# Sharing the copies of the transposed attention between ScalarE and VectorE in the last two batches of a graph network kernel

## The chip, the cores and the metric

One NeuronCore of one Trainium2 chip. The metric is device time in microseconds (us), the median of the timed runs.

## What is computed

32 graphs (batches) of 256 nodes with 256 features go through two layers, each with a layer norm and a ReLU in front and a residual sum behind. Layer 0 averages over neighbours, layer 1 is attention with 8 heads of 32 features whose scores are multiplied by the adjacency matrix before the softmax:

```python
    h = jnp.maximum(_layernorm(x, axis=-1), 0.0)
    x = x + _L0_gnn_ref(h, adj, L0_gnn_W)          # relu([h, adj @ h / deg] @ W.T)
    h = jnp.maximum(_layernorm(x, axis=-1), 0.0)
    x = x + _L1_gnn_ref(h, adj, adj, Wq, bq, Wk, bk, Wv, bv, Wo, bo, 256)
# inside _L1_gnn_ref, with q, k, v projected from h:
        scores = jnp.einsum('bhqd,bhkd->bhqk', q, k) * SCALE
        scores = scores * (adj_matrix + bond_matrix)[:, None, :, :]
        attn = jax.nn.softmax(scores, axis=-1)
        ctx = jnp.einsum('bhqk,bhkd->bhqd', attn, v)
        return jnp.einsum('bse,fe->bsf', ctx, Wo) + bo
```

## The kernel before

The kernel is a software pipeline over batches, with each engine's order written out by hand and every dependence a semaphore wait. An iteration of batch b has 8 steps, one per head, and in each step an engine does a fixed list of work for several heads and batches at different stages. This text writes "step 30.5" for step 5 of the iteration of batch 30, and "head 30.1" for head 1 of batch 30. Iterations up to 3 and from 28 on are unrolled; those between run in a loop. Projections, layer norms and layer 0 are made for batches up to four ahead of the iteration, so iterations 30 and 31 have hardly anything left but attention, and iterations 32 to 34 drain the pipeline.

The path of one head through the engines, in order:

- TensorE: `scores` of head g+1 in step g, into `ps_s` (two PSUM buffers).
- VectorE: `masked_scores` of head g+1 in step g (two halves, each with the row maximum, L632). It waits for the scores and for the exponentials of the head two before, since `masked` has two buffers.
- GpSimd: `negative_maxima` of head g in step g (`neg_max`, L793), behind `normalised_attention` of head g-2 on the same engine.
- ScalarE: `exponentials` of head g in step g (L504, two halves).
- VectorE: `inverse_sums` of head g, the last entry of step g (`inv_sum`, L642); it waits for the exponentials.
- GpSimd: `normalised_attention` of head g-2 in step g (`attn`, L803, two halves); it waits for `inv_sum` and for the transposes of the head two before, since `attn` has two buffers.
- TensorE: `attn_transposed` of head g-3 in step g, four 128x128 transposes into `ps_t[g % 2]`; it waits for `attn` and until the head two before has been copied out of the same buffer.
- ScalarE: `attn_copy` of head g-4 in step g (L514), from `ps_t` into `attn_t` in SBUF, the first entry of the step, ahead of the exponentials of head g.
- TensorE: `context` of the first four heads of the batch before in step 2, of the last four in step 4 (L362); it waits until these heads are copied.

Behind the context of a batch, ScalarE rounds it (`ctxt_hi`, L526, in step 4 of the next iteration, ahead of that step's exponentials), VectorE takes the rest (`ctxt_lo`, L734, in step 5, ahead of `inv_sum`), TensorE multiplies with the output weights (12 matmuls at L314, in step 0 of the iteration after, ahead of the transposes of that step), and VectorE adds the residual (`out_sb`, L660). GpSimd makes that residual in step 1 (`x1_biased`, L849). All engines take their instructions strictly in the order written.

Of the kernel before, what the change touches and what calls it, by code (L numbers as in the profile page):

```python
# [14 lines left out]
H = 8  # L15
D = F // H
G = P // D
# [28 lines left out]
def shifted(i, by):  # L46
    return (i[0], i[1] + by)


def wait_count(eng, sem, i, per=1, more=0):  # L50

    j, c = i
    fixed = per * c + more
    if isinstance(j, int):
        if fixed > 0:
            eng.wait_ge(sem, fixed)
    else:
        assert 2 * per * FIRST_PAIR + fixed > 0
        eng.wait_ge(sem, j * (2 * per) + fixed)
# [23 lines left out]
def build(nc, x, adjq, adjt, w0, wq, wk, wv, wo, bq, bk, bv, bo, out):  # L83
    B = x.shape[0]
    assert B % 2 == 0 and B >= 16 and N == 2 * P and F == 2 * P

    with ExitStack() as ctx:
# [6 lines left out]
        def sem(name):  # L94
            return ctx.enter_context(nc.semaphore(name))
# [43 lines left out]
        attn_t = sb("attn_t", [P, H, T, N])  # L139
# [5 lines left out]
        ps_t = [ps("ps_t0"), ps("ps_t1")]  # L145
# [20 lines left out]
        s_inv = sem("s_inv")  # L166
        s_attn = sem("s_attn")
        s_attn_t = sem("s_attn_t")
        s_attn_copied = sem("s_attn_copied")

        s_ctx_half, s_ctx = sem("s_ctx_half"), sem("s_ctx")
        s_ctx_hi, s_ctx_lo = sem("s_ctx_hi"), sem("s_ctx_lo")
# [23 lines left out]
        def there(i, by=0):  # L196

            return not isinstance(i[0], int) or 0 <= i[1] + by < B
# [4 lines left out]
        def head_there(i, g):  # L203

            return there(i, g // H)

        def run(eng, iteration):

# [97 lines left out]
        def _(pe):  # L306
# [39 lines left out]
            def attn_transposed(i, g):  # L346

                wait_count(pe, s_attn, i, H, g + 1)
                wait_count(pe, s_attn_copied, i, H, g - 1)
                transposed(ps_t[g % 2], attn[g % 2]).then_inc(s_attn_t, 1)  # L350

            def warm(count):
# [26 lines left out]
            def iteration(i):  # L379
                for g in range(H):  # L380
                    if head_there(i, g + 1):
                        scores(i, g + 1)
                    if g == 0 and there(i, -2):
                        m = shifted(i, -2)
# [6 lines left out]
                    if g == 1 and there(i, 3):  # L391
                        m = shifted(i, 3)
# [10 lines left out]
                    if g == 4 and there(i, -1):  # L403
                        m = shifted(i, -1)

                        wait_count(pe, s_attn_copied, m, H, H)
                        context(m, 1).then_inc(s_ctx, 1)
                    if g == 5 and there(i, 3):
                        m = shifted(i, 3)
# [9 lines left out]
                    if g == 7 and there(i, 2):  # L419
                        m = shifted(i, 2)  # L420
# [13 lines left out]
                    if g == 0 and there(i, 2):  # L434
                        m = shifted(i, 2)
# [8 lines left out]
                    if g == 1 and there(i, 1):  # L444
                        m = shifted(i, 1)
# [9 lines left out]
                    if g == 2 and there(i, -1):  # L455
                        m = shifted(i, -1)

                        wait_count(pe, s_attn_copied, m, H, G)
                        wait_count(pe, s_v_copied, m, 1, 1)
                        wait_count(pe, s_ctx_lo, m, 1, 0)  # L460
                        if at_start(m, 0):
                            pe.wait_ge(s_bias_copied, 1)
                        context(m, 0).then_inc(s_ctx_half, 1)
                    if g == 4 and there(i, 3):
                        m = shifted(i, 3)
# [9 lines left out]
                    if g == 4 and there(i, 2):  # L475
                        m = shifted(i, 2)
# [9 lines left out]
        def _(act):  # L486
# [29 lines left out]

            def iteration(i):
                for g in range(H):
                    if head_there(i, g - 4):
                        attn_copy(i, g - 4)  # L520
                    if g == 4 and there(i, -1):
                        m = shifted(i, -1)
# [4 lines left out]
                    if g == 4 and there(i, 1):  # L527
                        m = shifted(i, 1)
# [5 lines left out]
                    if g == 6 and there(i, 3):  # L534
                        m = shifted(i, 3)
# [8 lines left out]
                    if g == 7 and there(i, 2):  # L544
                        m = shifted(i, 2)
# [8 lines left out]
                    if g == 1 and there(i, 3):  # L554
                        m = shifted(i, 3)
# [5 lines left out]
                    if g == 4 and there(i, 3):  # L561
                        m = shifted(i, 3)
# [8 lines left out]
                    if g == 4 and there(i, 2):  # L571
                        m = shifted(i, 2)
# [5 lines left out]
                    if g == 6 and there(i, 2):  # L578
                        m = shifted(i, 2)
# [16 lines left out]
        def _(dve):  # L596
            v = nc.vector
# [19 lines left out]
            def normalised(dst, src, mv, rstd):  # L617
# [2 lines left out]
                                           ALU.subtract, ALU.mult)  # L620
                return last

            def masked_scores(i, g):

                p, m = g % 2, (i[1] + g // H) % 2
                wait_count(dve, s_scores, i, H, g + 1)
                wait_count(dve, s_exp, i, H, g - 1)
                if g % H == 0:
                    wait_dma(dve, s_mask, shifted(i, g // H))
                pass_waits(dve, s_passed)  # L630
                for t in range(T):
                    last = v.tensor_tensor_reduce(out=masked[p][:, t, :], in0=ps_s[p][:, t, :], in1=mask[m][:, t, :],  # L632
                                                  scale=1.0, scalar=LOWEST, op0=ALU.mult, op1=ALU.max,
                                                  accum_out=row_max[:, p, t:t + 1])
                last.then_inc(s_masked, 1)
# [14 lines left out]
            def iteration(i):  # L650
                for g in range(H):
                    if head_there(i, g + 1):
                        masked_scores(i, g + 1)
                    if g == 0 and there(i, -2):
                        m = shifted(i, -2)

                        wait_count(dve, s_out, m, 1, 1)
                        wait_count(dve, s_x1_biased, m, 1, 1)
                        wait_dma(dve, s_stored, shifted(m, -2))
                        v.tensor_tensor(out_sb[m[1] % 2][:, :, :], ps_front[0][:, :, :],  # L660
                                        x1_biased[m[1] % 2][:, :, :], ALU.add)\
                         .then_inc(s_added, 1)
                    if g == 0 and there(i, 2):
                        m = shifted(i, 2)
# [8 lines left out]
                    if g == 1 and there(i, 2):  # L673
                        m = shifted(i, 2)
# [231 lines left out]
```

## Time and profile before

| | |
|---|---|
| median of 3 runs | 635.02 us (634.85 to 635.38) |
| profiled execution, its own time | 633.49 us |
| span of its instructions | 631.6 us |
| busy: TensorE, VectorE, ScalarE, GpSimd | 608.5, 556.8, 542.3, 461.0 us |
| chain of work that ended last | TensorE 88%, VectorE 4%, ScalarE 3%, issue 3%, GpSimd 2% |
| granted TensorE clock | 1.00 of full speed |

Times in rows count from the start of the span. A row of the timeline has start, duration, engine, line of the kernel, operation, output and inputs, shapes and count; in brackets stands the idle time of the engine just before, and what ended it. Durations overlap a little, since an engine begins an instruction before the one ahead has drained: the step from one start to the next is what an instruction costs on a busy engine.

### The profile page before, as it was taken

What the parts mean: (1) busy time and instruction counts of PE and PEld (TensorE: products, weight loads), DVE (VectorE), ACT (ScalarE), POOL (GpSimd) and SP (SyncE); (2) the same over time, 40 slices, a digit from 0 to 9 for tenths busy, and PEclk for the clock granted to TensorE, in tenths of its full rate; (3) what the DMA queues carried; (4) which work ended last, traced back from release to release, by engine and by line L of the source; (5) the groups of instructions that cost most, each with busy time, mean ns of one, the idle gap of its engine ahead of it and who ended that gap; (6) DMA issues with size and microseconds to landing.
All of it is one profiled execution on the core that took longest, in us unless ns stands there. A gap on an engine that the chain in (4) does not pass through costs nothing.

```text
span 631.6 us, 21369 instructions
## 1 busy us (share of the span) xinstructions
PE 608.5 (96%) x5554; PEld 555.4 (88%) x5554; DVE 556.8 (88%) x2149; ACT 542.3 (86%) x1606; POOL 461.0 (73%) x1000
## 2 busy tenths in 40 slices
PE   7779999999999999999999999999999999999975
PEld 6778999999999999999999999999999999999764
DVE  5789999999998999999999999999999999998763
ACT  3349998989998898999888899988889988888995
POOL 3358778787778787777878777887877787876673
PEclk9999999999999999999999999999999999999999
DMA  5375565655666665566565555656555555654520
GB/s 183 89 197 142 155 168 149 184 134 148 154 158 166 158 165 132 148 164 163 149 175 152 135 145 166 169 147 173 152 135 155 158 166 158 177 151 117 127 75 35
DMA packets 50997, 94.30 MB, mean 149 GB/s; under 512 B 9233, under 2 KB 9234, under 8 KB 50962
## 3 DMA queue, kind: packets, MB, share of 16 engines
q1 hardware_dynamic: 50962, 93.89, 56.0%
q8 instruction: 15, 0.25, 0.2%
q14 instruction: 20, 0.16, 0.1%
HBM read 26.74 MB, written 8.39 MB: 56 GB/s over the span
## 4 chain that ended last, share of the span: by engine, by line
PE 88%; DVE 4%; issue 3%; ACT 3%; POOL 2%; POOLq 0%; DMA 0%; DVEq 0%; ACTq 0%; SPq 0%
PE ps_front L314 48%; PE ps_t L323 17%; PE ps_s L341 10%; PE ps_ctx L362 9%; PE ps_front L323 4%; ACT probs L504 2%; DVE masked L632 1%; POOL rstd L828 1%; DVE y L619 0%; DVE stats L603 0%; POOL attn L803 0%; DVE kq L763 0%; DVE l_sum L670 0%; ACT attn_t L514 0%; DVE out_sb L660 0%
## 5 line engine op out<-in xcount | busy, mean ns | idle before, releaser
L803 POOL TENSOR_SCALAR attn<-probs,inv_sum 128x256 f32<-128x256 f32 x512 | 255.8, 512 | 109.8 <-DVE inv_sum L642 41.8
L504 ACT ACTIVATE probs<-masked,neg_max 128x256 f32<-128x256 f32 x512 | 256.7, 507 | 52.9 <-POOL neg_max L793 51.5
L632 DVE CUSTOM_DVE_ANT_0 masked<-ps_s,mask 128x256 f32<-128x256 f32 x512 | 193.9, 416 | 24.3 <-PE ps_s L341 13.1
L323 PE MATMUL ps_t<-ident,attn 128*128 128x128 f32 x1024 | 155.8, 274 | 7.1 <-ACT attn_t L514 5.3
L514 ACT ACTIVATE attn_t<-ps_t 128x512 f32<-128x512 f32 x256 | 151.3, 591 | 0.5 <-PE ps_t L323 0.5
L323 PEld LDWEIGHTS ps_t<-ident,attn 128*128 128x128 f32 x1024 | 116.6, 140 | 21.9 <-issue 13.4
L341 PE MATMUL ps_s<-kq_stack 96*128 96x256 f32 x512 | 119.0, 314 | 0.0
L504 ACT ACTIVATION_READ_ACCUMULATOR probs<-masked,neg_max 128x1 f32 x512 | 99.9, 195 | 0.0
L341 PEld LDWEIGHTS ps_s<-kq_stack 96*128 96x128 f32 x512 | 77.7, 191 | 12.9 <-DVE row_max L632 12.3
L314 PE MATMUL ps_front<-w_hi,h1t_hi 128*128 128x256 f32 x256 | 74.6, 291 | 1.0 <-DVE h1t_lo L647 0.9
L314 PE MATMUL ps_front<-h2t_hi,w_hi 128*128 128x256 f32 x256 | 72.1, 281 | 1.7 <-DVE h2t_lo L728 1.7
L314 PE MATMUL ps_front<-h2t_lo,w_hi 128*128 128x256 f32 x256 | 71.7, 280 | 0.0
L314 PE MATMUL ps_front<-h2t_hi,w_lo 128*128 128x256 f32 x256 | 71.5, 279 | 0.0
L314 PE MATMUL ps_front<-w_hi,h1t_lo 128*128 128x256 f32 x256 | 71.5, 279 | 0.0
L314 PE MATMUL ps_front<-w_lo,h1t_hi 128*128 128x256 f32 x256 | 71.5, 279 | 0.0
L362 PE MATMUL ps_ctx<-attn_t,v_sb 128*32 128x256 f32 x1024 | 68.3, 385 | 0.9 <-ACT attn_t L514 0.9
L793 POOL TENSOR_SCALAR neg_max<-row_max 128x2 f32<-128x2 f32 x256 | 49.3, 193 | 12.9 <-DVE row_max L632 5.4
L314 PEld LDWEIGHTS ps_front<-h2t_hi,w_hi 128*128 128x128 f32 x256 | 48.1, 188 | 2.2 <-issue 1.7
L314 PEld LDWEIGHTS ps_front<-w_hi,h1t_hi 128*128 128x128 f32 x256 | 48.3, 189 | 1.6 <-DVE h1t_lo L647 1.0
L642 DVE RECIPROCAL inv_sum<-row_sum 128x2 f32<-128x2 f32 x256 | 39.1, 153 | 11.2 <-ACT probs L504 11.0
L314 PEld LDWEIGHTS ps_front<-h2t_lo,w_hi 128*128 128x128 f32 x256 | 48.2, 188 | 0.0
L314 PEld LDWEIGHTS ps_front<-w_lo,h1t_hi 128*128 128x128 f32 x256 | 48.2, 188 | 0.0
(75 smaller groups left out, 1519.0 us busy)
## 6 DMA issues: line engine op xcount, KB each, us to landing
kq_stack<-kq SPq DMA_DIRECT2D x384, 128.0 KB, 2.7
x_sb<-x SPq DMA_DIRECT2D x32, 256.0 KB, 2.8
adjt_sb<-adjt SPq DMA_DIRECT2D x32, 256.0 KB, 4.3
adjq_sb<-adjq SPq DMA_DIRECT2D x32, 256.0 KB, 2.9
mask<-adjq_sb SPq DMA_DIRECT2D x32, 256.0 KB, 2.3
out<-out_sb SPq DMA_DIRECT2D x32, 256.0 KB, 2.8
w_raw<-w SPq DMA_DIRECT2D x2, 256.0 KB, 3.5
w_raw<-wq SPq DMA_DIRECT2D x1, 256.0 KB, 5.4
```

What stands on the lines that cost most here:

```text
L314: last = mm(dst[:, o, :], stationary[a][:, first_s + c, o * P:o * P + P], moving[b][:, first_m + c, :], start=(c == 0 and n == 0), stop=(c ...
L323: last = nc.tensor.transpose(dst[:, f, t * P:t * P + P], src[:, t, f * P:f * P + P], ident[:, :])
L341: last = mm(ps_s[g % 2][:, t, :], kq_stack[p][:, j, 1, ft, t * P:t * P + P], kq_stack[p][:, j, 0, ft, :], start=True, stop=True)
L362: last = mm(ps_ctx[D * j:D * j + D, ft, :], v_sb[i[1] % 2][:, c, D * h:D * h + D], attn_t[:, h, c, :], start=(c == 0), stop=(c == T - 1))
L504: last = nc.scalar.activation(probs[p][:, t, :], masked[p][:, t, :], ACT.Exp, bias=neg_max[:, p, t:t + 1], scale=SCALE2, accum_out=row_sum ...
L514: nc.scalar.activation(attn_t[:, g % H, :, :], ps_t[g % 2][:, :, :], copy)\
L632: last = v.tensor_tensor_reduce(out=masked[p][:, t, :], in0=ps_s[p][:, t, :], in1=mask[m][:, t, :], scale=1.0, scalar=LOWEST, op0=ALU.mult ...
L642: v.reciprocal(inv_sum[:, p, :], row_sum[:, p, :]).then_inc(s_inv, 1)
L793: gp.tensor_scalar(neg_max[:, p, :], row_max[:, p, :], -SCALE2, 0.0, ALU.mult, ALU.add)\
L803: last = gp.tensor_scalar(attn[p][:, t, :], probs[p][:, t, :], inv_sum[:, p, t:t + 1], 0.0, ALU.mult, ALU.add)
L828: gp.tensor_tensor(rstd2[:, :], var2[:, :], minus_half[:, :], ALU.pow)\
```

## The change

In the last two batches, the copies of the odd heads out of `ps_t` go from ScalarE to VectorE: 8 of the 256 copies. On VectorE a copy of head g-4 stands in step g behind `masked_scores` of head g+1 and ahead of everything else in that step. It counts a semaphore of its own, `s_attn_copied_v`, so TensorE, where it waited for one count of copies, now waits for two. In the diff stand the helper functions, then three waits of TensorE, then ScalarE's step and VectorE's.

```diff
+        shared_from = H * (B - 2)
+        def copied_by_vector(i, g):
+            return isinstance(i[0], int) and H * i[1] + g >= shared_from and g % 2 == 1
+        def wait_copied(eng, i, count):
+            shared = H * i[1] + count - shared_from if isinstance(i[0], int) else 0
+            if shared <= 0:
+                wait_count(eng, s_attn_copied, i, H, count)
+            else:
+                eng.wait_ge(s_attn_copied, shared_from + (shared + 1) // 2)
+                if shared > 1:
+                    eng.wait_ge(s_attn_copied_v, shared // 2)
...
-                wait_count(pe, s_attn_copied, i, H, g - 1)
+                wait_copied(pe, i, g - 1)
...
-                        wait_count(pe, s_attn_copied, m, H, H)
+                        wait_copied(pe, m, H)
...
-                        wait_count(pe, s_attn_copied, m, H, G)
+                        wait_copied(pe, m, G)
...
-                    if head_there(i, g - 4):
+                    if head_there(i, g - 4) and not copied_by_vector(i, g - 4):
                         attn_copy(i, g - 4)
...
+            def attn_copy(i, g):
+                wait_count(dve, s_attn_t, i, H, g + 1)
+                used = shifted(i, g // H)
+                wait_count(dve, s_ctx if g % H >= G else s_ctx_half, used, 1, 0)
+                v.tensor_copy(attn_t[:, g % H, :, :], ps_t[g % 2][:, :, :]).then_inc(s_attn_copied_v, 1)
...
                     if head_there(i, g + 1):
                         masked_scores(i, g + 1)
+                    if head_there(i, g - 4) and copied_by_vector(i, g - 4):
+                        attn_copy(i, g - 4)
```

The order of the instructions at three places, from the programs as built. Lines behind the change are 16 to 25 higher in the changed file. On VectorE in step 30.5, from the `inv_sum` of head 30.4 to that of head 30.5, before:

```order
L642 RECIPROCAL inv_sum<-row_sum 128x2
L632 ISA masked,row_max<-ps_s,mask 128x256
L632 ISA row_max 128x1
L632 ISA masked,row_max<-ps_s,mask 128x256
L632 ISA row_max 128x1
L734 TENSOR_TENSOR ctxt_lo<-ps_ctx,ctxt_hi 128x512
L642 RECIPROCAL inv_sum<-row_sum 128x2
```

and with the change:

```order
L665 RECIPROCAL inv_sum<-row_sum 128x2
L655 ISA masked,row_max<-ps_s,mask 128x256
L655 ISA row_max 128x1
L655 ISA masked,row_max<-ps_s,mask 128x256
L655 ISA row_max 128x1
L644 COPY attn_t<-ps_t 128x512
L759 TENSOR_TENSOR ctxt_lo<-ps_ctx,ctxt_hi 128x512
L665 RECIPROCAL inv_sum<-row_sum 128x2
```

The copy of head 30.1 has come in between the masked scores and `ctxt_lo`. Step 31.5 reads the same way, with the copy of head 31.1. On ScalarE in steps 31.2 to 31.4, from the copy of head 30.6 to the exponentials of head 31.4, before:

```order
L514 ACTIVATE attn_t<-ps_t 128x512
L504 ACTIVATE probs,row_sum<-masked,neg_max 128x256 x2
L514 ACTIVATE attn_t<-ps_t 128x512
L504 ACTIVATE probs,row_sum<-masked,neg_max 128x256 x2
L514 ACTIVATE attn_t<-ps_t 128x512
L526 ACTIVATE ctxt_hi<-ps_ctx 128x512
L504 ACTIVATE probs,row_sum<-masked,neg_max 128x256 x2
```

and with the change (the last row joins the exponentials of heads 31.4 and 31.5):

```order
L530 ACTIVATE attn_t<-ps_t 128x512
L520 ACTIVATE probs,row_sum<-masked,neg_max 128x256 x4
L530 ACTIVATE attn_t<-ps_t 128x512
L542 ACTIVATE ctxt_hi<-ps_ctx 128x512
L520 ACTIVATE probs,row_sum<-masked,neg_max 128x256 x4
```

The copy of head 30.7, which stood right behind the exponentials of head 31.2, is gone from ScalarE; on VectorE it stands in step 31.3, behind the `inv_sum` of head 31.2 and the masked scores of head 31.4. On VectorE at the end, from the `inv_sum` of heads 31.6 and 31.7 on, before:

```order
L642 RECIPROCAL inv_sum<-row_sum 128x2 x2
L660 TENSOR_TENSOR out_sb<-ps_front,x_biased 128x512
L734 TENSOR_TENSOR ctxt_lo<-ps_ctx,ctxt_hi 128x512
L660 TENSOR_TENSOR out_sb<-ps_front,x_biased 128x512
L87 UNCONDITIONAL_BRANCH
```

and with the change:

```order
L665 RECIPROCAL inv_sum<-row_sum 128x2
L644 COPY attn_t<-ps_t 128x512
L665 RECIPROCAL inv_sum<-row_sum 128x2
L685 TENSOR_TENSOR out_sb<-ps_front,x_biased 128x512
L644 COPY attn_t<-ps_t 128x512 x2
L759 TENSOR_TENSOR ctxt_lo<-ps_ctx,ctxt_hi 128x512
L685 TENSOR_TENSOR out_sb<-ps_front,x_biased 128x512
```

The copy of head 31.3 now stands between the two inverse sums, and those of heads 31.5 and 31.7 behind `out_sb` of batch 30.

## Rows read from the trace of the kernel before

**Rows 1.** Busy time per stretch: stretch, length, then PE, PEld, DVE, ACT, POOL, clock, DMA.

```profile
600.00:610.00 10.00, 7.88 (x70) 6.43 (x67) 6.90 (x34) 10.00 (x34) 6.66 (x19) 1.00 0.36 91
610.00:620.00 10.00, 7.13 (x70) 5.17 (x71) 6.00 (x31) 9.26 (x32) 7.73 (x19) 1.00 0.08 29
```

**Rows 2.** Timeline of ScalarE: copy 30.2, exponentials 30.6, copy 30.3.

```profile
605.10 0.59 ACT L514 ACTIVATE attn_t<-ps_t 128x512 f32<-128x512 f32 x1
605.58 0.52 ACT L504 ACTIVATE probs<-masked,neg_max 128x256 f32<-128x256 f32 x1
...
606.57 0.60 ACT L514 ACTIVATE attn_t<-ps_t 128x512 f32<-128x512 f32 x1
```

**Rows 3.** Groups of VectorE by form: busy us, mean ns, idle before.

```profile
L678 DVE SCALAR_TENSOR_TENSOR x<-l_sum,x_sb 128x512 f32<-128x512 f32 x32 | 26.2, 820 | 0.8 <-POOL x_biased L849 0.2
...
L660 DVE TENSOR_TENSOR out_sb<-ps_front,x_biased 128x512 f32<-128x512 f32 x32 | 22.0, 686 | 1.8 <-PE ps_front L314 1.8
...
L697 DVE COPY bv_wide<-bv_sb 128x256 f32<-128x256 f32 x1 | 0.3, 281 | 0.0
```

**Rows 4.** Timeline of VectorE, steps 30.5 and 30.6 (masked 30.6 and 30.7).

```profile
603.97 0.42 DVE L632 CUSTOM_DVE_ANT_0 masked<-ps_s,mask 128x256 f32<-128x256 f32 x1
...
604.66 0.69 DVE L734 TENSOR_TENSOR ctxt_lo<-ps_ctx,ctxt_hi 128x512 fp32r<-128x512 f32 x1
605.26 0.15 DVE L642 RECIPROCAL inv_sum<-row_sum 128x2 f32<-128x2 f32 x1
...
606.13 0.08 DVE L632 DVE_READ_ACCUMULATOR2_ANT row_max<- 128x1 f32 x1
```

**Rows 5.** Timeline of TensorE: scores of head 31.1, transposes of head 30.5.

```profile
606.27 0.50 PE L341 MATMUL ps_s<-kq_stack 96*128 96x256 f32 x2
...
608.04 0.60 PE L323 MATMUL ps_t<-ident,attn 128*128 128x128 f32 x4
```

**Rows 6.** Timeline of GpSimd: attention of heads 30.7 and 31.0.

```profile
608.84 0.94 POOL L803 TENSOR_SCALAR attn<-probs,inv_sum 128x256 f32<-128x256 f32 x2 [0.63 <-PE ps_t L323]
...
611.17 0.93 POOL L803 TENSOR_SCALAR attn<-probs,inv_sum 128x256 f32<-128x256 f32 x2
```

**Rows 7.** Timeline of ScalarE: exponentials 31.2, copy 30.7, context of batch 30.

```profile
612.30 0.51 ACT L504 ACTIVATE probs<-masked,neg_max 128x256 f32<-128x256 f32 x1 [0.74 <-POOL neg_max L793]
...
613.29 0.58 ACT L514 ACTIVATE attn_t<-ps_t 128x512 f32<-128x512 f32 x1
...
615.24 0.58 ACT L526 ACTIVATE ctxt_hi<-ps_ctx 128x512 fp32r<-128x512 f32 x1
```

**Rows 8.** Timeline of TensorE: second half of the context of batch 30.

```profile
613.92 1.07 PE L362 MATMUL ps_ctx<-attn_t,v_sb 128*32 128x256 f32 x16 [0.87 <-ACT attn_t L514]
```

**Rows 9.** Timeline of VectorE: inverse sums 31.2, masked scores 31.4.

```profile
613.42 0.17 DVE L642 RECIPROCAL inv_sum<-row_sum 128x2 f32<-128x2 f32 x1 [1.34 <-ACT probs L504]
613.61 0.42 DVE L632 CUSTOM_DVE_ANT_0 masked<-ps_s,mask 128x256 f32<-128x256 f32 x1
```

**Rows 10.** Timeline of VectorE, step 31.5.

```profile
617.71 0.69 DVE L734 TENSOR_TENSOR ctxt_lo<-ps_ctx,ctxt_hi 128x512 fp32r<-128x512 f32 x1
618.32 0.15 DVE L642 RECIPROCAL inv_sum<-row_sum 128x2 f32<-128x2 f32 x1
```

**Rows 11.** Timeline of GpSimd: negative maxima of head 31.7.

```profile
619.61 0.19 POOL L793 TENSOR_SCALAR neg_max<-row_max 128x2 f32<-128x2 f32 x1
```

**Rows 12.** Timeline of ScalarE: exponentials of head 31.7.

```profile
620.10 0.51 ACT L504 ACTIVATE probs<-masked,neg_max 128x256 f32<-128x256 f32 x1
```

**Rows 13.** Timeline of VectorE: inverse sums 31.7, output of batch 30.

```profile
621.22 0.17 DVE L642 RECIPROCAL inv_sum<-row_sum 128x2 f32<-128x2 f32 x1 [1.30 <-ACT probs L504]
621.33 0.69 DVE L660 TENSOR_TENSOR out_sb<-ps_front,x_biased 128x512 f32<-128x512 f32 x1
```

**Rows 14.** Timeline of TensorE: transposes of head 31.7, context of batch 31.

```profile
622.61 0.66 PE L323 MATMUL ps_t<-ident,attn 128*128 128x128 f32 x4 [0.17 <-POOL attn L803]
623.20 1.93 PE L362 MATMUL ps_ctx<-attn_t,v_sb 128*32 128x256 f32 x32
```

More of the change, by code:

```diff
@@ L168, in build @@
         s_attn_t = sem("s_attn_t")
-        s_attn_copied = sem("s_attn_copied")
+        s_attn_copied, s_attn_copied_v = sem("s_attn_copied"), sem("s_attn_copied_v")
         s_ctx_half, s_ctx = sem("s_ctx_half"), sem("s_ctx")
```

## The prediction

> **What bounds the kernel now.** I read the busy times by stretch first, then the timelines of the four engines from 600 us on, where the changed batches lie. In the main part TensorE is the bound, but the change does not touch it. In the stretches that it does touch TensorE is busy 7.88 and 7.13 us of 10 and ScalarE 10.00 and 9.26 us [rows 1]. So ScalarE looks like the bound of the tail. One head costs it 0.99 us for the exponentials (605.58 to 606.57) and 0.48 us for the copy (605.10 to 605.58) [rows 2], 1.47 us together. By that count alone, six copies less ahead of the last exponentials would give back 6 x 0.48 = 2.9 us.
>
> But ScalarE is not all of the chain. In step 31.2 its exponentials wait 0.74 us for GpSimd's `neg_max` [rows 7], whose attention of head 30.7 waited 0.63 us for TensorE's transposes [rows 6]; TensorE's context of batch 30 waits 0.87 us for a copy [rows 8]; VectorE stands idle 1.34 us before one inverse sum and 1.30 us before another, waiting for exponentials [rows 9, 13]. The loop is exponentials, `inv_sum`, `attn`, `neg_max`, exponentials, and VectorE has two places in it. The question is therefore what a copy does in VectorE's queue, not what its absence does in ScalarE's.
>
> **What a copy costs.** The profile has no copy of 128x512 from PSUM on VectorE. The nearest row is `out_sb`, which reads the same amount from PSUM: 686 ns [rows 3], and on a busy queue 0.60 us from start to start, as `ctxt_lo` shows (604.66 to 605.26) [rows 4]. From below stands the one COPY of the trace, 128x256 within SBUF in 281 ns [rows 3]: twice the elements take between 0.28 and 0.56 us, in the middle 0.42, which would be 0.33 from start to start. From above stands `x1`, two SBUF inputs, 820 ns [rows 3], so 0.73 from start to start. I take 0.60, the row with the same source and size; 0.33 and 0.73 stay as ends. The Trainium skill ("VectorE: DVE Perf Modes", section "Why PSUM operands drop a tier") says that a PSUM operand of 4-byte elements runs at one element a cycle while a copy within SBUF runs at two; if that is so, 0.60 holds and the sum below stands, and if the copy kept the SBUF rate the sum would be the 1.0 us of the third rival. No run here shows it yet.
>
> A consumer on TensorE begins 0.05 us behind the end of a copy's row (613.29 + 0.58 = 613.87, context at 613.92) [rows 7, 8]. So a VectorE copy lets TensorE go 0.69 + 0.05 = 0.74 us after its start. Of the 8 copies, those of heads 30.3, 30.5, 31.3 and 31.7 cost nothing by my reading. Those of heads 30.3 and 30.5 stand in steps whose exponentials are late already by term 1, so that VectorE waits behind the copy anyway; that of head 31.3 falls into the 1.30 us before the last `inv_sum` [rows 13], that of head 31.7 under the first half of the context of batch 31. Without that cover each costs up to 0.60. The other four lie on the chain.
>
> *Term 1, head 30.1 in step 30.5: +0.60.* The masked scores of head 30.6 start at 603.97 and end their turn at 604.66, where `ctxt_lo` begins and then `inv_sum` of head 30.5 at 605.26 [rows 4]. The copy comes in at 604.66, and `ctxt_lo`, `inv_sum` and the masked scores of head 30.7 behind it are late by 0.60. These masked scores end at 606.13 + 0.08 = 606.21 [rows 4], and the scores of head 31.1, which need their PSUM buffer, start at 606.27 [rows 5]: no slack. Behind them on TensorE come the output product of batch 29 and the transposes of head 30.5, at 608.04 [rows 5]; GpSimd waits for these with the attention of head 30.7 (608.84), and goes on without a gap (`neg_max`, the residual, attention of head 31.0 at 611.17) [rows 6] to the `neg_max` for which the exponentials of head 31.2 wait at 612.30 [rows 7]. All of it moves to 612.90. That ScalarE reaches this place earlier, by the copies of heads 30.1, 30.3 and 30.5, is lost, since it waits there already.
>
> *Term 2, head 30.7 in step 31.3: +0.87.* On ScalarE this copy began 0.99 us behind the start of the exponentials of head 31.2 (612.30 to 613.29), and let the context go at 613.92 and `ctxt_hi` at 615.24 [rows 7, 8], 2.94 us behind that start. On VectorE it stands behind `inv_sum`, 1.12 us behind the same start (613.42), 0.19 to the masked scores (613.61) [rows 9], 0.69 for these (603.97 to 604.66) [rows 4]; then 0.74 to the context and 1.07 for the context [rows 8]: 1.12 + 0.19 + 0.69 + 0.74 + 1.07 = 3.81 us. That is 0.87 more. `ctxt_hi` is queued on ScalarE ahead of the exponentials of head 31.4, so ScalarE stands still, and everything behind is late.
>
> *Term 3, head 31.1 in step 31.5: +0.30.* As in term 1 the copy goes in front of `ctxt_lo` (617.71) and `inv_sum` of head 31.5 (618.32) [rows 10], 0.60 us. From here the chain is `attn` of that head, `neg_max` of head 31.7, exponentials. Before, that `neg_max` was done at 619.61 + 0.19 = 619.80 [rows 11] and ScalarE came to the exponentials at 620.10 [rows 12], because of its copy of head 31.3; that copy is gone, so the 0.30 us of slack take up half of the 0.60.
>
> *Term 4, head 31.5 in step 32.1: +0.06.* Before, the transposes of head 31.7 begin at 622.61, 1.39 us behind the last `inv_sum` (621.22), waiting for `attn` [rows 13, 14]. They also need `ps_t` to be free of head 31.5. On VectorE its copy stands behind `out_sb` of batch 30: 0.11 to `out_sb` (621.22 to 621.33) [rows 13], 0.60, and 0.74: 1.45 us. Behind this the last copy, of head 31.7, is covered by the first half of the context (the 32 matmuls take 1.93 us) [rows 14].
>
> The sum is 0.60 + 0.87 + 0.30 + 0.06 = 1.83 us more, on the profiled execution's 633.49 us (span 631.6): 635.3 us. The median of the runs is 1.53 us above that execution, 635.02; on it the sum gives 636.9 us, 0.29% more. A difference of 0.2%, 1.27 us, is about what a measurement of this kernel can tell from no change.
>
> **The rivals.**
> *ScalarE is the bound, and the time falls.* For it: 10.00 us of 10 busy [rows 1]. Six copies less give 635.0 - 2.9 = 632.1 us. It decides if VectorE's copies fit into its gaps without moving `inv_sum`, and if `neg_max` is there when ScalarE comes free. Against it: steps 30.5 and 31.5, where `ctxt_lo` fills VectorE's queue without a gap [rows 4, 10], and the 0.74 us in which ScalarE waits for `neg_max` now [rows 7]. Chance 0.05.
> *The two effects cancel.* The copies at step 30.5 and 31.5 delay, but ScalarE, freed, runs ahead and takes the delay up everywhere, as it does with half of term 3. 635.0 us. Against it: in terms 1 and 2 the waits are on GpSimd and TensorE, and ScalarE's lead is of no use to them. Chance 0.08.
> *The copy is fast.* At 0.33 from start to start and 0.42 + 0.05 to TensorE, term 1 is 0.33, term 2 is 0.87 - 0.27 = 0.60, terms 3 and 4 go to 0.03 and 0: 1.0 us, 636.0 us, within 0.2%. Chance 0.09.
> *The copy, or its second semaphore on TensorE, is dear.* At 0.73, terms 1 to 4 grow by 0.13 each to 2.35 us; with another 0.1 us at each of the two places where TensorE waits for VectorE (terms 2 and 4) it is 2.6 us, 637.6 us. The reading of 820 ns is of an instruction that competes with GpSimd for SBUF, and a copy has no SBUF input. The Trainium skill ("SBUF — State Buffer", section "Who interferes with whom") says that a VectorE instruction with at most one SBUF input, outside the two-port modes, does not contend with GpSimd, by which 0.60 would be right; the profile has no such copy to test it. Chance 0.12.
>
> **How the numbers follow.** My forecast, terms of about the size given, has 0.66. Faster by over 0.2%: 0.05. Within 0.2%: the cancelled and the fast case, 0.17. Slower: 0.66 + 0.12 = 0.78. The range runs from just under the fast case, 635.9, to 637.8, a little above the dear one; it leaves out the first two rivals, 0.13. The predicted time is 636.9 us.
>
> **What the profile after would show.** Eight COPY rows `attn_t<-ps_t` of about 0.69 us on VectorE, 248 copies on ScalarE. Term 1: the copy of head 30.1 between masked scores and `ctxt_lo`, and exponentials of head 31.2 that start about 0.6 us later than 612.30 and still wait for `neg_max`. Term 2: TensorE's context of batch 30 waiting for VectorE's `attn_t`, and ScalarE idle over 1 us before `ctxt_hi` of batch 30. Term 3: exponentials of head 31.7 waiting for `neg_max` where before they followed a copy. ScalarE busy for less of 600 to 620 us than before, in a longer span. The prediction is wrong if the exponentials of head 31.2 do not move, if ScalarE does not wait before that `ctxt_hi`, or if the copy takes well under 0.6 us.

## The result and the profile after

The changed kernel takes 637.97 us (median of 8 runs, 637.66 to 639.73), the kernel before 634.93 us in the runs beside it (8 runs, 632.77 to 636.07). The ratio is 1.0056 [1.004, 1.0071]: slower by 3.04 us, where 1.83 us had been forecast, and 0.17 us outside the range. By the interval it is 2.5 to 4.5 us slower, so the end of the range, 637.8 us, is not clear of it. The profiled execution of the changed kernel took 638.63 us, with a span of 636.9.

The queues first. The groups of VectorE by form, 600 to 637 us (columns as in [rows 3]):

```profile
L644 DVE COPY attn_t<-ps_t 128x512 f32<-128x512 f32 x8 | 5.5, 686 | 0.8 <-PE ps_t L339 0.8
```

There are eight copies of 686 ns, the duration that the prediction took over from `out_sb` [rows 3]. Timeline of VectorE in step 30.5, which answers to [rows 4]:

```profile
604.65 0.69 DVE L644 COPY attn_t<-ps_t 128x512 f32<-128x512 f32 x1
605.25 0.68 DVE L759 TENSOR_TENSOR ctxt_lo<-ps_ctx,ctxt_hi 128x512 fp32r<-128x512 f32 x1
605.85 0.15 DVE L665 RECIPROCAL inv_sum<-row_sum 128x2 f32<-128x2 f32 x1
605.92 0.41 DVE L655 CUSTOM_DVE_ANT_0 masked<-ps_s,mask 128x256 f32<-128x256 f32 x1
```

`ctxt_lo` and `inv_sum` are late by 0.59 us (604.66 and 605.26 before), as term 1 says. Timeline of ScalarE at the places that the terms speak of (the exponentials of heads 30.4 and 31.2, `ctxt_hi` of batch 30, the exponentials of head 31.7; all but the first answer to [rows 7, 12]):

```profile
602.64 0.51 ACT L520 ACTIVATE probs<-masked,neg_max 128x256 f32<-128x256 f32 x1
...
615.32 0.51 ACT L520 ACTIVATE probs<-masked,neg_max 128x256 f32<-128x256 f32 x1 [0.74 <-POOL neg_max L818]
...
619.86 0.60 ACT L542 ACTIVATE ctxt_hi<-ps_ctx 128x512 fp32r<-128x512 f32 x1 [1.91 <-PE ps_ctx L378]
...
625.14 0.51 ACT L520 ACTIVATE probs<-masked,neg_max 128x256 f32<-128x256 f32 x1 [0.39 <-POOL neg_max L818]
```

Every place that the prediction named waits for what it named. But the exponentials of head 31.2, which were to be late by 0.6, start at 615.32 instead of 612.30, 3.0 us late. The busy time by stretch says why (length, PE, PEld, DVE, ACT, POOL, granted clock, DMA):

```profile
600.00:605.00 5.00, 3.12 (x34) 2.19 (x32) 2.98 (x16) 5.00 (x17) 3.03 (x8) 0.99 0.72 183
605.00:610.00 5.00, 4.52 (x22) 4.55 (x22) 4.08 (x18) 3.40 (x13) 2.45 (x8) 0.50 0.00 0
610.00:615.00 5.00, 3.93 (x36) 3.29 (x35) 2.98 (x11) 2.02 (x7) 3.11 (x6) 0.83 0.14 56
615.00:620.00 5.00, 3.30 (x33) 1.84 (x26) 2.40 (x13) 2.77 (x10) 2.45 (x8) 0.85 0.01 3
620.00:625.00 5.00, 4.11 (x26) 3.73 (x26) 3.12 (x14) 3.99 (x14) 3.17 (x9) 0.81 0.00 0
```

The eighth figure is TensorE's granted clock. It was 1.00 in both stretches of [rows 1]; here it is 0.50, that is 1.2 GHz of 2.4, throughout 605 to 610 us, and 0.81 to 0.85 on average in the three stretches behind. TensorE did the same work there in more time. Its timeline, what precedes that, and its later wait ahead of the context of batch 30:

```profile
605.48 1.09 PE L339 MATMUL ps_t<-ident,attn 128*128 128x128 f32 x4 [2.37 <-DVE attn_t L644]
...
608.08 0.41 PE L330 MATMUL ps_front<-w_hi,ctxt_hi 128*128 128x256 f32 x1
...
610.64 1.05 PE L339 MATMUL ps_t<-ident,attn 128*128 128x128 f32 x4
...
618.17 1.65 PE L378 MATMUL ps_ctx<-attn_t,v_sb 128*32 128x256 f32 x16 [1.70 <-DVE attn_t L644]
```

The first matmul of the same product in the kernel before:

```profile
606.61 0.28 PE L314 MATMUL ps_front<-w_hi,ctxt_hi 128*128 128x256 f32 x1
```

TensorE stood idle for 2.37 us, for the copy of head 30.1 on VectorE, ahead of the transposes of head 30.3. These then take 1.09 us, and the output product of batch 29 goes from 608.08 to 610.64, 2.56 us; before, it began at 606.61, that stretch ended at 608.04 [rows 5] and took 1.43. GpSimd's attention of head 30.7, which needs the transposes behind it, waits 2.74 us instead of 0.63 [rows 6]:

```profile
611.89 0.93 POOL L828 TENSOR_SCALAR attn<-probs,inv_sum 128x256 f32<-128x256 f32 x2 [2.74 <-PE ps_t L339]
```

So there are two theories of the missing 1.2 us. **Clock**: the queue terms are about as forecast, and the new waits of TensorE (2.37 us here, 1.70 ahead of the context of batch 30) let its clock fall, which costs on top of them. **Queue**: the waits themselves are longer than counted, and the lower clock in this profile is by the way.

### The profile page after: what moved, and what is told of

It is laid out like the page before. It is cut to its first block, busy times and chain, and to the rows that moved or that the text cites. A ratio compares the mean times of both kernels' runs of the same rounds, so it can differ in the third digit from the quotient of the medians.

```text
span 636.9 us, 21373 instructions
## 1 busy us (share of the span) xinstructions
PE 613.9 (96%) x5554; PEld 560.7 (88%) x5554; DVE 560.6 (88%) x2157; ACT 539.2 (85%) x1598; POOL 458.5 (72%) x1000
## 4 chain that ended last, share of the span: by engine, by line
PE 87%; DVE 4%; issue 3%; ACT 2%; DMA 1%; POOL 1%; SPq 1%; DVEq 0%; POOLq 0%; ACTq 0%
PE ps_front L330 47%; PE ps_t L339 17%; PE ps_s L357 10%; PE ps_ctx L378 10%; PE ps_front L339 4%; ACT probs L520 1%; DVE masked L655 1%; DMA bv_sb<-bv 1%; DMA adjq_sb<-adjq 1%; POOL attn L828 1%; DVE attn_t L644 0%; POOL rstd L853 0%; DVE kq L788 0%; DVE l_sum L695 0%; DVE y L635 0%
## 5 line engine op out<-in xcount | busy, mean ns | idle before, releaser
L339 PE MATMUL ps_t<-ident,attn 128*128 128x128 f32 x1024 | 158.0, 277 | 7.5 <-DVE attn_t L644 4.7
L530 ACT ACTIVATE attn_t<-ps_t 128x512 f32<-128x512 f32 x248 | 146.6, 591 | 0.8 <-PE ps_t L339 0.8
L339 PEld LDWEIGHTS ps_t<-ident,attn 128*128 128x128 f32 x1024 | 118.3, 141 | 22.4 <-issue 14.0
```

The lines of the kernel that those rows point to most:

```text
L339: last = nc.tensor.transpose(dst[:, f, t * P:t * P + P], src[:, t, f * P:f * P + P], ident[:, :])
L530: nc.scalar.activation(attn_t[:, g % H, :, :], ps_t[g % 2][:, :, :], copy)\
```

## The experiments

The kernel before was run beside each group of kernels: 134 runs in four groups, on four chips, with medians of 635.27, 635.09, 635.0 and 635.4 us. Their time goes with the mean granted clock: 633.43 us (median of 32 runs) at a clock of 1.000, 635.0 (56 runs) at 0.997, 635.95 (44 runs) at 0.995, 637.33 (2 runs) at 0.992. A fall, below, is a stretch in which the profile shows the clock at its lower level. The profiled execution of before, 633.49 us, had none, like those 32. None of the 8 runs of the changed kernel was without: 0.991 to 0.995.

Some kernels add matmuls of `ident` by `ident` into PSUM that is free at that place and not read, so that TensorE is busy where it waited; "held" below means that. Each new kernel had 12 runs.

**Dummy matmuls in four waits of the last batches (fill).** Clock theory against queue theory.

```diff
+FILL = {(30, 6): 8, (31, 2): 3, (31, 4): 6, (31, 6): 5}
+            def keep_busy(i, g):
+                count = FILL.get((i[1], g), 0) if isinstance(i[0], int) else 0
+                if count:
+                    pe.wait_ge(s_k_lo, B)
+                for n in range(count):
+                    mm(ps_front[2][:, n % T, :P], ident[:, :], ident[:, :], start=True, stop=True)
...
                     if head_there(i, g - 3):
+                        if g != 4:
+                            keep_busy(i, g)
                         attn_transposed(i, g - 3)
```

(and the same call ahead of the second half of the context).

> The changed kernel, with 22 dummy matmuls of the identity into a PSUM buffer that nobody reads any more, on TensorE at the four places where it waits for a copy by VectorE (8 ahead of the transposes of head 30.3, 3 ahead of those of 30.7, 6 ahead of the context of batch 30, 5 ahead of the transposes of 31.3). Theory A (queue terms of 1.8 to 2.1 us, plus a TensorE clock that falls because the new waits leave TensorE idle): the granted clock stays at 1.00 through the tail, the output product of batch 29 takes 1.4 us instead of 2.6, exponentials of head 31.2 start at about 612.9, the span is about 633.5 and the time 636.8 against 635.0 of before. Rival B (the falling clock costs nothing, the queue terms are larger than predicted): the time stays 3 us above before, the exponentials of head 31.2 start near 615. Rival C (the clock falls for another reason than idle TensorE): the clock still falls to 0.5 near 605 us.

Measured 635.9 us, ratio 1.0011 [0.9999, 1.0022]. Its stretches (columns as above):

```profile
45.00:50.00 5.00, 4.04 (x21) 3.84 (x22) 4.44 (x22) 3.70 (x13) 4.58 (x12) 0.70 0.79 203
605.00:610.00 5.00, 4.42 (x37) 4.08 (x37) 4.46 (x21) 3.85 (x14) 3.25 (x9) 1.00 0.00 1
620.00:625.00 5.00, 3.54 (x30) 3.17 (x30) 3.80 (x14) 3.73 (x14) 3.30 (x10) 1.00 0.00 0
```

In the last batches the clock is whole, the product of batch 29 takes 1.44 us, and 2.07 of the 3.04 us are gone (637.97 - 635.9). The queue theory, by which matmuls of no use give nothing back, falls. The queues are still there: the five runs of fill at a clock of 1.000 have a median of 635.58, 2.15 us above the 633.43 of before. The first row is what the expectation missed: this execution has a fall at the start of the kernel, 45 to 50 us, which neither the change nor these matmuls touch.

**The copy of head 30.1 alone (only_301), the copy first in its step (first), and the four copies that were to cost nothing (rest).** Edits: `copied_by_vector` returns true for one head, and `wait_copied` counts by the same list; `attn_copy` stands ahead of `masked_scores`; or true for heads 30.3, 30.5, 31.3, 31.7.

```diff
-            return isinstance(i[0], int) and H * i[1] + g >= shared_from and g % 2 == 1
+            return isinstance(i[0], int) and H * i[1] + g - shared_from in VECTOR_HEADS
...
+                    if head_there(i, g - 4) and copied_by_vector(i, g - 4):
+                        attn_copy(i, g - 4)
                     if head_there(i, g + 1):
                         masked_scores(i, g + 1)
-                    if head_there(i, g - 4) and copied_by_vector(i, g - 4):
-                        attn_copy(i, g - 4)
```

> Of the eight copies only that of head 30.1 goes to VectorE, the other seven stay on ScalarE. TensorE's wait ahead of the transposes of head 30.3 stays as long as in the changed kernel (about 2.4 us idle). Theory A: term 1 (0.60 us) and the first fall of the clock (in the changed kernel's trace the exponentials of head 31.2 are 3.0 us late, so 2.4 us of it by the clock): 2.5 to 3.0 us above before, a granted clock of about 0.5 between 605 and 610 us. Rival B (queue terms alone): 0.6 us above before.

> The changed kernel, with each VectorE copy ahead of the masked scores of its step instead of behind them, so that TensorE is let go 0.69 us earlier. Theory A: TensorE's longest waits shrink to 1.7 us and 1.0 us; term 2 falls from 0.87 to about 0.2, the sum to 1.2 to 1.4 us, and if the clock holds the time is 636.3; if it still falls at 605 us it is 637.5 to 638.5. Rival D (it is not the place in VectorE's queue that matters, only VectorE's added work): no change against the changed kernel, 638.

> Only the copies of heads 30.3, 30.5, 31.3 and 31.7 go to VectorE, the four that the prediction counted as free. Theory A: 0 to 0.4 us above before (head 30.3 may cost up to 0.4 when term 1 no longer covers it), TensorE's waits stay under 2 us and the clock at 1.00: 635.0 to 635.4. Rival E (every copy on VectorE costs alike, 3.0 us over eight): 1.5 us above before, 636.5.

Measured 635.29 us (633.78 to 637.93; 1.0008 [0.999, 1.0027]), 636.36 (633.91 to 637.27; 1.0012 [0.9999, 1.0026]) and 635.16 (633.77 to 636.61; 0.9992 [0.9979, 1.0006]). The medians decide nothing, for falls of the clock spread each of them over 3 to 4 us. The two runs of only_301 at a clock of 1.000 took 633.78 and 634.04, about 0.5 us over the 633.43 of before; its two at 0.992 took 637.85 and 637.93. That only_301 would lose 2.5 to 3.0 us was a miss. In its profile the same 2.37 us of idle time stands ahead of the same transposes:

```profile
605.59 0.63 PE L339 MATMUL ps_t<-ident,attn 128*128 128x128 f32 x4 [2.37 <-DVE attn_t L644]
```

In that of rest the clock fell too, against the expectation, and there TensorE's waits ahead of it are no longer than in the kernel before. One stretch of rest, then the timeline of TensorE in rest and in the kernel before:

```profile
605.00:610.00 5.00, 3.98 (x22) 3.79 (x23) 4.37 (x21) 4.90 (x18) 3.27 (x9) 0.73 0.04 8
```

```profile
605.49 0.63 PE L339 MATMUL ps_t<-ident,attn 128*128 128x128 f32 x4 [1.25 <-ACT attn_t L530]
...
606.95 0.81 PE L339 MATMUL ps_t<-ident,attn 128*128 128x128 f32 x4 [0.53 <-ACT attn_t L530]
```

```profile
604.37 0.63 PE L323 MATMUL ps_t<-ident,attn 128*128 128x128 f32 x4 [1.28 <-ACT attn_t L514]
...
605.84 0.63 PE L323 MATMUL ps_t<-ident,attn 128*128 128x128 f32 x4 [0.54 <-ACT attn_t L514]
```

So a long wait is not the only thing that precedes a fall, and which execution has one is not set by the program alone. To measure the queue terms the clock has to be held.

**Held at the start and in the last batches (steady, after_steady, first_steady, term2_steady).** steady is the kernel before with 6 matmuls ahead of the first two heads' transposes and 20 in TensorE's waits of the last batches, ahead of the last output product too; the others are the changed kernel, the one with the copy first, and one with head 30.7's copy alone on VectorE, all held, with 19 to 26 matmuls in the last batches as their waits allow. `warm(3)` issues three of them.

```diff
                     if head_there(i, g - 3):
                         if g != 4:
                             keep_busy(i, g)
+                        if at_start(i, 0) and g in (3, 4):
+                            warm(3)
                         attn_transposed(i, g - 3)
```

> The kernel before (all copies on ScalarE), with dummy matmuls in TensorE's waits: 3 each ahead of the transposes of the first two heads of the kernel, and 20 spread over the waits of the tail. Theory A (the kernel before loses time in most executions to a clock that falls at these two places): granted clock 1.00 in nearly every run, times at the level that runs of before at 1.000 have, 633.1 to 633.5, that is 1.9 us below the median of before. Rival F (the scatter of before has another cause): the median stays at 635.3, or the dummy matmuls cost time.

> The changed kernel with dummy matmuls at the start as in the run beside it and 26 in the tail, in the longer waits there. Theory A: granted clock 1.00, and 2.0 to 2.3 us more than the kernel before with its clock held, 635.5; the sum of the four terms of the prediction was 1.83. Rival G (the queue terms are much smaller, and the clock is most of the change): under 1 us more, 634.3.

> The changed kernel with each VectorE copy ahead of the masked scores of its step, and dummy matmuls that hold the clock. Theory A: terms 1, 3 and 4 as they were, term 2 less by the 0.69 us of the masked scores: 1.83 - 0.69 = 1.1 us more than the kernel before with its clock held, 634.5. Rival D (only VectorE's added work counts, not its place): 2.2 us more, 635.5.

> Only the copy of head 30.7 goes to VectorE, and dummy matmuls hold the clock. Theory A: term 2 alone, 0.87 us more than the kernel before with its clock held: 634.2, with the first ctxt_hi of the last two batches (that of batch 30) late by 0.9 us. Rival E (every copy alike): 2.2 / 8 = 0.3 us more.

Measured 633.54 us (633.18 to 634.18; 0.9981 [0.997, 0.9992]), 635.88 (635.6 to 636.27), 634.65 and 634.49. All these runs have a clock of 0.999 or 1.000. With the clock held the scatter shrinks from 4 us to 1, the kernel before gets faster, and the change costs 635.88 - 633.54 = 2.34 us. Head 30.7's copy alone costs 0.95 (term 2 said 0.87), and with the copy first in its step all eight cost 1.11.

**The other terms, held (term3_steady, counted_steady, rest_steady), and two even heads (best_steady).** Only head 31.1; only the four heads with a term; only the four without; and heads 30.0 and 31.0, with the copy first in its step.

```diff
-VECTOR_HEADS = ()
+VECTOR_HEADS = (9,)
...
+VECTOR_HEADS = (1, 7, 9, 13)
...
+VECTOR_HEADS = (3, 5, 11, 15)
...
+VECTOR_HEADS = (0, 8)
```

> Only the copy of head 31.1 goes to VectorE, and dummy matmuls hold the clock (633.54 us measured for the kernel before with its clock held so). Theory A: term 3 alone, 0.3 to 0.4 us more than that, 633.9. Rival H (the slack on ScalarE isn't there and the whole copy counts): 0.6 us more, 634.1.

> The copies of heads 30.1, 30.7, 31.1 and 31.5 go to VectorE, the four that the prediction put on the chain, the other four stay on ScalarE; dummy matmuls hold the clock. Theory A: nearly all of the 2.34 us that the changed kernel costs with its clock held, 635.6 to 635.9. Rival E (every copy alike): half of it, 634.7.

> The other four, heads 30.3, 30.5, 31.3 and 31.7, go to VectorE, and dummy matmuls hold the clock. The prediction: nothing, 633.5. Theory A as mended by the run without dummy matmuls (its five executions at a granted clock of 1.000 lay 0.6 us above those of before): 0.4 to 0.6 us more, 634.0, because the copy of head 30.3 costs something where that of head 30.1 does not hide it. Rival E (every copy alike): 1.2 us more, 634.7.

> The copies of heads 30.0 and 31.0 alone go to VectorE, ahead of the masked scores of steps 30.4 and 31.4, where VectorE waits and ScalarE has ctxt_hi next; dummy matmuls hold the clock. Theory A: ScalarE reaches ctxt_hi 0.48 us earlier and VectorE loses nothing that is waited for: 0.2 to 0.4 us less than the kernel before with its clock held, 633.2. Rival (work taken from ScalarE gives nothing, since the chain runs through TensorE's context): 633.5.

Measured 634.07, 635.77, 633.98 and 633.28 us, against 633.54: +0.53, +2.23, +0.44, -0.26. The four counted heads bring nearly all of the 2.34 us of the whole change. The other four cost 0.44 alone and only 0.11 on top of them, which is within the scatter. That fits the cover that the prediction named, exponentials already late by term 1, which is there only when term 1 is; which of the four costs the 0.44 was not tried. For head 31.1 alone 0.3 to 0.4 had been expected, and 0.53 was measured. best_steady is the fastest kernel here (0.9974 [0.9964, 0.9983] against before), but nearly all of that is the held clock: 0.26 us is less than the kernel before differs between chips, so the choice of heads is not shown to gain.

**The start held alone, before and after, and fewer dummies ahead of the context (start_before, start_after, after_steady2).** start_before and start_after are steady and after_steady with no added matmul left in the last batches; after_steady2 has four instead of six ahead of the context.

```diff
-FILL = {(30, 6): 8, (31, 2): 3, (31, 4): 6, (31, 6): 5, (33, 0): 4}
+FILL = {}
...
+FILL = {(30, 6): 8, (31, 2): 3, (31, 4): 4, (31, 6): 5, (33, 0): 4}
```

> The kernel before with the six dummy matmuls at its start only, none in the tail. Theory A: the clock still falls in the tail in a part of the executions: median 633.4 to 634.8, with executions at 633.4 where it does not. If all falls of the kernel before were at its start: 633.4 in all.

> The changed kernel with the six dummy matmuls at its start only. Theory A: the new waits of 2.4 and 1.7 us let the clock fall in the tail in nearly every execution: 636.5 to 637.8, none at a clock of 1.000, and 0.8 to 2.0 us above the changed kernel with its clock held throughout. Rival (the missing part of the change is not the clock in the tail): 635.5 to 635.9.

> The changed kernel with its clock held as before, but 4 instead of 6 dummy matmuls ahead of the context of batch 30, where the six ended 0.27 us behind the copy. Theory A: 0.2 to 0.3 us less than with six, 635.6, so that the queue terms sum to 2.0 to 2.1 us.

Measured 633.62 (633.17 to 635.42), 636.71 (635.61 to 638.65) and 635.71 us (635.32 to 636.97). That no run of start_after would have a whole clock was a miss: 4 of 12 had it, 635.61 to 635.76, and the other 8, at 0.991 to 0.997, took 636.46 to 638.65. Two stretches of its profile, which is one of the 8:

```profile
605.00:610.00 5.00, 4.54 (x28) 4.58 (x29) 4.09 (x19) 3.39 (x13) 2.43 (x8) 0.66 0.02 5
...
620.00:625.00 5.00, 3.80 (x22) 3.83 (x23) 3.37 (x15) 3.86 (x14) 2.98 (x8) 0.71 0.00 0
```

With these medians the 3.04 us come apart in two. What stays with the clock held is 635.71 - 633.54 = 2.17, the queues. The four whole-clock runs of start_after bear it out without a dummy matmul in the last batches: their median of 635.71 is 2.28 us above the 633.43 of before. The other 0.87 us go when the clock is held in both kernels.

Where these 0.87 arise is less sure. From the kernel as changed to its start held is 637.97 - 636.71 = 1.26 us, from there to all held 636.71 - 635.71 = 1.00. For the kernel before the same steps are 634.93 - 633.62 = 1.31 and 633.62 - 633.54 = 0.08. By these medians the start costs both kernels the same and the last batches cost 0.92 us more with the change. But the times lie in groups, with and without a fall, and a median jumps from one group to the other. Of start_before 5 of 12 runs lie in the upper group (634.85 to 635.42, the others up to 633.64), of start_after 8 of 12. By means the 0.92 is 0.31, and 5 and 8 of 12 are not clear of chance. The medians also come from several chips, whose runs of before differ by up to 0.4 us. That the last batches have a part in it is seen in the changed kernel's profile, whose clock is 1.00 from 45 to 50 us and falls only from about 605 us on, and in fill.

The queue terms one by one are in the profile of after_steady2, whose clock is 1.00 in every stretch from 600 us on. Timeline of ScalarE (rows of the same instructions as in the changed kernel above):

```profile
602.90 0.51 ACT L535 ACTIVATE probs<-masked,neg_max 128x256 f32<-128x256 f32 x1
...
613.01 0.51 ACT L535 ACTIVATE probs<-masked,neg_max 128x256 f32<-128x256 f32 x1 [0.74 <-POOL neg_max L833]
...
616.98 0.60 ACT L557 ACTIVATE ctxt_hi<-ps_ctx 128x512 fp32r<-128x512 f32 x1 [1.32 <-PE ps_ctx L387]
...
622.26 0.51 ACT L535 ACTIVATE probs<-masked,neg_max 128x256 f32<-128x256 f32 x1 [0.86 <-POOL neg_max L833]
...
627.56 0.60 ACT L557 ACTIVATE ctxt_hi<-ps_ctx 128x512 fp32r<-128x512 f32 x1 [2.36 <-PE ps_ctx L387]
```

The last row is `ctxt_hi` of batch 31. The steps from row to row are 10.11, 3.97, 5.28 and 5.30 us. In the kernel before the first and the last of these instructions read:

```profile
602.66 0.51 ACT L504 ACTIVATE probs<-masked,neg_max 128x256 f32<-128x256 f32 x1
...
625.20 0.60 ACT L526 ACTIVATE ctxt_hi<-ps_ctx 128x512 fp32r<-128x512 f32 x1 [1.30 <-PE ps_ctx L362]
```

With the rows at 612.30, 615.24 and 620.10 between them [rows 7, 12] the steps are 9.64, 2.94, 4.86 and 5.10. The terms are so 0.47, 1.03, 0.42 and 0.20. Their sum is 2.12, beside 2.17 from the medians.

## Why the prediction was right in its direction and wrong in its size

The rival by which ScalarE is the bound and the time falls had the weight of [rows 1] behind it and is refuted: with the clock held (after_steady2) ScalarE is busy 12.67 us of 600 to 615, against 14.26 before, and the time grew. The cancelled case is out by the same growth, and the fast case because the copy takes 686 ns. The dear case was right in one part of its size: at the two places where TensorE waits for VectorE (terms 2 and 4) it put another 0.1 us, and 0.09 is there; that the second semaphore is its cause is not shown (below).

**Term 1** (0.60 forecast, 0.47 with the clock held): the place, the 0.60 in front of `inv_sum` and the chain by TensorE and GpSimd to `neg_max` are there. What was too much is the step from `inv_sum` to the masked scores. It was 0.17 us before (605.26 [rows 4] to 605.43) and is 0.07 now (605.85 to 605.92), which makes up 0.10 of the 0.13 us; why it shrank was not tried. Timeline of VectorE before:

```profile
605.43 0.42 DVE L632 CUSTOM_DVE_ANT_0 masked<-ps_s,mask 128x256 f32<-128x256 f32 x1
```

**Term 2** (0.87, 1.03): the five links are there, in after_steady2 1.13 + 0.19 + 0.69 + 0.83 + 1.13 = 3.97 us. The last two had been put too small. Timeline of VectorE, then of TensorE:

```profile
614.14 0.17 DVE L680 RECIPROCAL inv_sum<-row_sum 128x2 f32<-128x2 f32 x1 [1.34 <-ACT probs L535]
614.33 0.42 DVE L670 CUSTOM_DVE_ANT_0 masked<-ps_s,mask 128x256 f32<-128x256 f32 x1
...
615.02 0.69 DVE L659 COPY attn_t<-ps_t 128x512 f32<-128x512 f32 x1
```

```profile
615.85 1.07 PE L387 MATMUL ps_ctx<-attn_t,v_sb 128*32 128x256 f32 x16 [0.21 <-DVE attn_t L659]
```

The copy ends at 615.71 and the context begins 0.14 us later, where I had carried over the 0.05 between ScalarE and TensorE; and `ctxt_hi` starts 1.13 behind the context's start, not 1.07. The 0.05 came from a single place. At the five places in the trace of before where transposes wait for ScalarE's copy they begin 0.14 or 0.15 us behind its end, as at 605.84, where the copy ends at 605.10 + 0.59 = 605.69 [rows 2]. So 0.14 is not peculiar to VectorE or to a second semaphore; why the context followed ScalarE's copy sooner is not shown.

**Terms 3 and 4** (0.30 and 0.06; 0.42 and 0.20): term 3 names the path by `inv_sum` of head 31.5, and another ends last. GpSimd's attention of head 31.5 waits for TensorE's transposes of head 31.3, and these for VectorE's copy of head 31.1. VectorE, TensorE and GpSimd in after_steady2:

```profile
619.47 0.69 DVE L659 COPY attn_t<-ps_t 128x512 f32<-128x512 f32 x1
...
620.67 0.16 DVE L680 RECIPROCAL inv_sum<-row_sum 128x2 f32<-128x2 f32 x1
```

```profile
620.30 1.06 PE L340 MATMUL ps_t<-ident,attn 128*128 128x128 f32 x8 [0.75 <-DVE attn_t L659]
...
624.93 0.63 PE L340 MATMUL ps_t<-ident,attn 128*128 128x128 f32 x4 [0.37 <-DVE attn_t L659]
```

```profile
621.13 0.94 POOL L843 TENSOR_SCALAR attn<-probs,inv_sum 128x256 f32<-128x256 f32 x2 [1.05 <-PE ps_t L340]
```

GpSimd in the kernel before:

```profile
618.70 0.94 POOL L803 TENSOR_SCALAR attn<-probs,inv_sum 128x256 f32<-128x256 f32 x2 [0.37 <-DVE inv_sum L642]
```

There the attention began 0.38 us behind the start of `inv_sum` (618.32 [rows 10]). By that path it would now begin at 620.67 + 0.38 = 621.05; it begins at 621.13, so 0.08 of term 3's 0.12 is this other wait. The hand-over of 0.14 instead of 0.05 explains 0.09 of term 4's 0.14. The rest of both is 0.04 to 0.05 us. Term 3 measured by itself was 0.53, with head 31.3's copy still on ScalarE.

All four terms together are 0.29 us larger than forecast. That alone would have given 635.02 + 2.12 = 637.1 us, inside the range. Whether the measured time ends in or out of the range is in part chance, since the end of the range lies within the interval; the part that the terms leave unexplained is not.

**The step that failed** is "on it the sum gives 636.9 us": adding terms read at a clock of 1.00 to a median of executions, as if the clock were the same in both. It rests on the one figure of 1.00 in the table of the profile before. The 1.53 us between the profiled execution and the median were noted and not asked after: steady shows that they are falls of the clock (635.09 in the runs beside it, 633.54 held). And TensorE's new waits were counted at their length alone; what they do to its clock was put at nothing, without a reason. The runs show in its place a clock of 0.50 behind the wait of 2.37 us, an output product of 2.56 us instead of 1.43, and 0.87 us of the 3.04 that go when the clock is held in both kernels. Fill shows that time comes back when TensorE is kept busy in these waits (637.97 to 635.9). How much of the 0.87 the new waits cause, and how much is the draw of executions, stays open: 0.92 by the medians of the start-held pair, 0.31 by its means.

The Trainium skill ("TensorE: Matmul & The Clock Gate", section "A second HAM failure mode: psum-queue depth-cycling") says of a kernel that cycles through PSUM that TensorE, briefly idle again and again between groups of matmuls, swings between the two clock levels; the profiles here agree (in the changed kernel 0.50 from 605 to 610 us, then 0.81 to 0.85 on average; in rest 0.73 on average, behind waits of 1.25 and 0.53 us). It was a reason to ask what the new waits do to the clock.

On the copy, the two places that the prediction cites agree with the trace. By the Trainium skill ("VectorE: DVE Perf Modes", section "Why PSUM operands drop a tier") a copy of 4-byte elements from PSUM has no faster mode: it takes 686 ns for 128x512, beside 288 ns for 128x256 within SBUF in the same trace. By the Trainium skill ("SBUF — State Buffer", section "Who interferes with whom") it does not contend with GpSimd: GpSimd's attention beside the copies keeps its 0.93 or 0.94 us [rows 6].

Open: why one execution of the same program has a fall and another none, with the same waits in front; and whether the 2.37 us wait of head 30.3's transposes or the number of waits raises their frequency. only_301 points to the first (down to 0.992 in 2 of 12, in 2 of 134 before), but rest fell without it.

## What to carry to other kernels

An engine that is nearly full may still be off the chain: find who waits for whom, and price a moved instruction by the queue that it enters, not by the one that it leaves. Before adding terms from a profile to a median, see whether the runs have the profile's clock; where they scatter in steps, group them by clock. And a new wait of TensorE between busy stretches may not be over when it ends: here the output product behind one took 2.56 us instead of 1.43, and a few matmuls of no use in that wait were a cheap test of it.

## What was unexpected of the hardware

Falls of the granted clock in 102 of 134 runs of a kernel whose profile showed none, each step down of 0.002 or 0.003 in the mean clock worth 0.95 to 1.6 us. Six matmuls at the start and twenty in the last batches, without use for the output, make the kernel before faster, 0.9981 [0.997, 0.9992]. One hand-over read from a trace need not be the usual one: in the kernel before, TensorE follows the end of ScalarE's copy by 0.14 or 0.15 us at five places and by 0.05 at one, the context, and in the changed kernel it follows VectorE's copies by 0.14 or 0.15.
